# Eight-core sandwich block: norms that read PSUM instead of two SBUF tiles, a first norm that only centres, constants and rotary tables built on POOL, fused ends of norms, a new order

### What does this kernel compute?

```python
x = x + layernorm(attn(layernorm(x)))          # x: 16 samples x 256 tokens x 128, float32
x = x + layernorm(ffn(layernorm(x)))

def attn(x):      # one key/value head for 8 query heads of 64
    xn = layer_norm(x) * norm_g
    q, k, v = l2norm((xn @ Wq) * 16) * 4, l2norm(xn @ Wk) * 4, xn @ Wv
    return layer_norm(softmax(q @ k.T) @ v @ Wout) * out_norm_g

def ffn(x):       # 2 layers
    h = shift_token(x)                          # columns 64:128 come from the token before
    q, k, v = heads(h @ wqkv)                   # 8 heads of 64
    q, k = rotary_xpos(l2norm(q) * qs, l2norm(k) * ks)
    x = x + local_attention(q, k, v, window=64) @ wo
    h = layernorm(shift_token(x)) * lg + lb
    a, g = split(h @ w1 + b1)
    return x + (a * gelu(g)) @ w2 + b2
```

### What does the change do?

- The identity, the shift and the corner matrix are no longer loaded; POOL builds each by a memset and an affine_select before the other presets. Two constants of the first l2norm are no longer preset.
- The first norm only subtracts the mean; its factor 1/sigma cancels in the l2norm of q and k (whose floor is scaled by the variance instead), and ScalarE multiplies v by it when it copies v out of PSUM.
- The tables for the rotary embedding are filled by POOL, behind its first step of stream 0, and no longer by DVE.
- The norms between the first attention and the layers work in place in PSUM, and one operation scales and adds the residual. ScalarE copies the sum to SBUF, where the end of the kernel needs it.
- In a feed-forward layer ScalarE copies the half of the tile that is not shifted into PSUM. The norm then is one operation on both PSUM banks in place of one on SBUF and one on PSUM.
- The last norm centres while POOL works, and one operation then scales and adds.
- The order strings of all engines are new.

```diff
-FIRST_LOADS, ROTARY_LOADS, LAYER_LOADS, FFN_LOADS = 2, 8, 1 + DEPTH, 5 + 4 * DEPTH
+FIRST_LOADS, ROTARY_LOADS, LAYER_LOADS, FFN_LOADS = 2, 6, 1 + DEPTH, 5 + 4 * DEPTH
...
+        def summed_at(l, part):
+            return 2 * part_at(l, part) - 1
+
+        def entering(l):
+            return 2 * l + 1
+
+        BEFORE = 2
+        COPIES = 3
+
+        def tile_at(l):
+            return BEFORE + COPIES * l + 1
+
+        def early_at(l):
+            return BEFORE + COPIES * l + 2
+
+        def normed_at(l):
+            return BEFORE + COPIES * (l + 1)
+
...
-            load_x(0)
-            load_x(1)
-            load(ident[:, :], ident_c, s_id)
-            for i in range(2, STREAMS):
+            for i in range(STREAMS):
                 load_x(i)
...
-            load(shift[:, :], shift_c, s_lr)
-            load(corner[:, :], corner_c, s_lr)
...
-                    sp.dma_start(out[s, cols(t), :], x1[i][:, :]).then_inc(s_st, 16)
+                    sp.dma_start(out[s, cols(t), :], y[i][:, :]).then_inc(s_st, 16)
...
             pool.memset(halfpow[:, :], -0.5).then_inc(s_init, 1)
             pool.memset(ones[:, :], 1.0).then_inc(s_init, 1)
+            pool.wait_ge(s_init, 2)
+            for step, (tile, ahead) in enumerate(((ident, 0), (shift, 1), (corner, 1 - P))):
+                pool.memset(tile[:, :], 0.0).then_inc(s_const, 1)
+                pool.wait_ge(s_const, 2 * step + 1)
+                pool.affine_select(tile[:, :], tile[:, :], [[-1, P]], ALU.not_equal, 1.0, base=ahead,
+                                   channel_multiplier=1).then_inc(s_const, 1)
             for i in range(STREAMS):
-                pool.memset(ss1[i][:, 0:HEADS, 1], (1e-12 / SIM_SCALE) ** 2).then_inc(s_init, 1)
-                pool.memset(ss1[i][:, HEADS:HEADS + 1, 1], 1e-24).then_inc(s_init, 1)
                 pool.memset(ss[i][:, :, 1], 1e-24).then_inc(s_init, 1)
                 pool.memset(hid[i][:, NCH - 1, :], 1.0).then_inc(s_init, 1)
             for s in range(SAMPLES):
                 pool.memset(v1[s][:, :, DH], 1.0).then_inc(s_init, 1)
             pool.wait_ge(s_init, PRESETS)
 
+            def fill_rotary_tables():
+                pool.wait_ge(s_lr, 16 * ROTARY_LOADS)
+                for l in range(DEPTH):
+                    for part in range(2):
+                        qs = qks[:, l, part, :].unsqueeze(1).broadcast_to([P, TILES, DH])
+                        pool.tensor_tensor(tab[l][:, :, part, 0, :], rot[:, :, part, 0, :], qs, ALU.mult)
+
+                        for a in range(2):
+                            this, other = (slice(DH // 2 * x, DH // 2 * (x + 1)) for x in (a, 1 - a))
+                            ins = pool.tensor_tensor(tab[l][:, :, part, 1, this], rot[:, :, part, 1, this],
+                                                    qs[:, :, other], ALU.mult)
+                ins.then_inc(s_wd, 1)
+
...
                     for n in range(3):
                         yield
                         norm_rstd(n)
+                        if n == 0 and i == 0:
+                            yield
+                            fill_rotary_tables()
 
...
                         pool.tensor_tensor(t1[i][:, this], t1[i][:, this], t2[i][:, this],
-                                           ALU.add).then_inc(qk_rot[i], 1)
+                                           ALU.add).then_inc(rot_n[i], 1)
 
                     for part in (K, Q):
                         yield
                         rotary_sum(part)
                         yield
                         pool.wait_ge(rn_ready[i], 1 + part_at(l, part))
-                        pool.wait_ge(qk_rot[i], part_at(l, part))
+                        pool.wait_ge(rot_n[i], summed_at(l, part))
...
                     act.wait_ge(qkv_ps[i], 1)
                     act.activation(sq[i][:, INNER:INNER + DH], A[:, P:P + DH], square).then_inc(sq_ready[i], 1)
-                    act.activation(v1[s][:, t, 0:DH], A[:, P + DH:P + 2 * DH], copy).then_inc(kv_sb[i], 1)
+                    act.wait_ge(rstd_ready[i], 1)
+                    act.activation(v1[s][:, t, 0:DH], A[:, P + DH:P + 2 * DH], affine,
+                                   scale=rstd[i][:, 0:1]).then_inc(kv_sb[i], 1)
...
+                    yield
+                    act.wait_ge(h_ready[i], 1)
+                    act.activation(x1[i][:, :], B[:, 0:P], copy).then_inc(xT_sb[i], 1)
 
...
                 def layer_ffn(l):
                     yield
+                    act.wait_ge(h_ready[i], entering(l) + 1)
+                    act.activation(B[:, 0:64], hm[i][l][:, 0:64], copy).then_inc(xT_sb[i], 1)
+                    yield
...
-            def fill_rotary_tables():
-                dve.wait_ge(s_lr, 16 * ROTARY_LOADS)
...
+                def centred(at):
+                    dve.tensor_scalar(at, at, mv[i][:, 0:1], None, ALU.subtract).then_inc(own[i], 1)
+                    links[i] += 1
+
+                def scaled_onto(dst, src, base):
+                    dve.wait_ge(own[i], links[i])
+                    return dve.scalar_tensor_tensor(out=dst, in0=src, scalar=rstd[i][:, 0:1], in1=base,
+                                                    op0=ALU.mult, op1=ALU.add)
+
+                def normed_heads(n):
+                    dve.wait_ge(ao_ps[i], n)
+                    sums = heads_and_sums(ps[i])
+                    link(dve.reciprocal(rsm[i][:, :, :], sums[:, :, :, DH]))
+                    dve.tensor_tensor(o[i][:, 0:INNER].rearrange("p (a h d) -> p a h d", a=2, d=DH), sums[:, :, :, 0:DH],
+                                      rsm[i][:, :, :].unsqueeze(3).broadcast_to([P, 2, HEADS // 2, DH]),
+                                      ALU.mult).then_inc(ao_sb[i], 1)
+
                 def attention_block():
 
                     yield
                     dve.wait_ge(s_ld[i], 16)
                     stats(xin[i][:, :])
+                    dve.tensor_scalar(y[i][:, :], xin[i][:, :], mv[i][:, 0:1], None, ALU.subtract).then_inc(y_ready[i], 1)
                     variance(1.0 + EPS, EPS * EPS)
                     yield
-                    dve.wait_ge(rstd_ready[i], 1)
-                    normed(y[i][:, :], xin[i][:, :]).then_inc(y_ready[i], 1)
+                    dve.wait_ge(var_ready[i], 1)
+                    dve.tensor_scalar(ss1[i][:, 0:HEADS, 1], arg[i][:, :].broadcast_to([P, HEADS]), (1e-12 / SIM_SCALE) ** 2,
+                                      None, ALU.mult).then_inc(own[i], 1)
+                    dve.tensor_scalar(ss1[i][:, HEADS:HEADS + 1, 1], arg[i][:, :], 1e-24, None, ALU.mult).then_inc(own[i], 1)
+                    links[i] += 2
                     yield
                     dve.wait_ge(sq_ready[i], 2)
                     link(dve.tensor_reduce(ss1[i][:, :, 0], by_head(sq[i][:, 0:INNER + DH]), AX_X, ALU.add))
@@ -572,33 +619,29 @@
                         rn[i][:, 0:HEADS].unsqueeze(2).broadcast_to([P, HEADS, DH]), ALU.mult).then_inc(qk_n[i], 1)
 
                     yield
-                    dve.wait_ge(ao_ps[i], 1)
-                    sums = heads_and_sums(ps[i])
-                    link(dve.reciprocal(rsm[i][:, :, :], sums[:, :, :, DH]))
-                    dve.tensor_tensor(o[i][:, 0:INNER].rearrange("p (a h d) -> p a h d", a=2, d=DH), sums[:, :, :, 0:DH],
-                                      rsm[i][:, :, :].unsqueeze(3).broadcast_to([P, 2, HEADS // 2, DH]),
-                                      ALU.mult).then_inc(ao_sb[i], 1)
+                    normed_heads(1)
 
                     yield
                     dve.wait_ge(out_ps[i], 1)
                     dve.wait_ge(s_lr, 16 * ROTARY_LOADS)
                     pr = B[:, 0:P]
                     stats(pr)
+                    scaled = A[:, 0:P]
                     link(dve.tensor_scalar(arg[i][:, :], mv[i][:, 1:2], EPS, EPS, ALU.add, ALU.mult),
-                         dve.scalar_tensor_tensor(out=y[i][:, :], in0=pr, scalar=mv[i][:, 0:1],
+                         dve.scalar_tensor_tensor(out=scaled, in0=pr, scalar=mv[i][:, 0:1],
                                                   in1=outg[:, :], op0=ALU.subtract, op1=ALU.mult))
-                    stats(y[i][:, :])
+                    stats(scaled)
                     dve.tensor_tensor(arg[i][:, :], arg[i][:, :], mv[i][:, 1:2], ALU.add).then_inc(var_ready[i], 1)
+                    centred(scaled)
                     yield
                     dve.wait_ge(rstd_ready[i], 2)
-                    link(normed(y[i][:, :], y[i][:, :]))
-                    dve.tensor_tensor(x1[i][:, :], xin[i][:, :], y[i][:, :], ALU.add).then_inc(x1_ready[i], 1)
+                    scaled_onto(pr, scaled, xin[i][:, :]).then_inc(x1_ready[i], 1)
                     dve.wait_ge(x1_ready[i], 1)
-                    stats(x1[i][:, :])
+                    stats(pr)
                     variance()
                     yield
                     dve.wait_ge(rstd_ready[i], 3)
-                    normed(h[i][0][:, :], x1[i][:, :]).then_inc(h_ready[i], 1)
```

(75 more changed lines are left out.)

### Where does the old version spend its time?

The page is one execution under the profiler, slowest core; times in us unless marked ns, Lnnn a source line. Parts: engine busy times, 40 slices in busy tenths (PEclk is TensorE's granted clock), DMA queues, the critical chain, the costliest instruction groups (busy, mean ns, idle before and its releaser), DMA issues.

```text
span 143.0 us, 3584 instructions; the slowest of 8 cores (140.6 to 143.1 us)
## 1 busy us (share of the span) xinstructions
PE 127.3 (89%) x1336; PEld 91.2 (64%) x1336; DVE 100.1 (70%) x304; ACT 100.4 (70%) x317; POOL 67.6 (47%) x96
## 2 busy tenths in 40 slices
PE   4998789998999898699789999989999899999980
PEld 1354529856476565377678855857657477998970
DVE  1556525479998999978853889688399667137894
ACT  3136792457473579798599998856999999965620
POOL 4330000031285777699742068473479996513122
PEclk9999999999999999999999999999999999999997
DMA  2739994000000020000300000000000041000011
GB/s 85 201 96 295 299 281 82 9 0 7 0 5 0 0 63 15 0 0 7 73 0 7 0 2 0 0 5 0 0 0 5 0 108 45 0 5 0 2 37 37
DMA packets 8482, 6.33 MB, mean 44 GB/s; under 512 B 3173, under 2 KB 7185, under 8 KB 8465
## 3 DMA queue, kind: packets, MB, share of 16 engines
q1 hardware_dynamic: 8033, 5.78, 14.8%
q10 hardware_dynamic: 432, 0.33, 0.7%
HBM read 4.79 MB, written 0.26 MB: 35 GB/s over the span
## 4 chain that ended last, share of the span: by engine, by line
PE 60%; DVE 20%; ACT 9%; issue 3%; DMA 3%; POOL 2%; SPq 1%; POOLq 0%; ACTq 0%; DVEq 0%
PE ps L757 11%; PE ps L704 6%; PE ps L853 6%; PE ps L743 6%; PE ps L699 5%; PE ps L811 5%; PE ps L827 4%; DVE y L547 4%; PE ps L715 4%; PE ps L864 3%; DVE st L538 3%; DMA ident<-in_ident_dram 3%; PE ps L803 2%; ACT p L434 2%; DVE mv L539 2%
## 5 line engine op out<-in xcount | busy, mean ns | idle before, releaser
L335 POOL TENSOR_TENSOR rstd<-arg,halfpow 128x1 f32<-128x1 f32 x24 | 13.2, 552 | 57.8 <-DVE arg L542 34.7
L757 PE MATMUL ps<-wqkv_s,xTs 128*128 128x512 f32 x48 | 23.6, 604 | 0.0
L478 ACT ACTIVATE ta<-ps,nmax 128x128 f32<-128x128 f32 x64 | 22.8, 376 | 0.8 <-DVE nmax L634 0.7
L346 POOL TENSOR_TENSOR ta<-ta,tb 128x512 f32<-128x512 f32 x16 | 20.4, 1274 | 4.6 <-DVE tb L615 4.4
L356 POOL TENSOR_TENSOR ta<-ta,rn 128x512 f32<-128x512 f32 x16 | 16.7, 1043 | 6.3 <-ACT rn L407 5.1
L362 POOL TENSOR_TENSOR ta<-ta,rsm 128x512 f32<-128x512 f32 x16 | 16.7, 1046 | 3.5 <-DVE rsm L639 3.3
L478 ACT ACTIVATION_READ_ACCUMULATOR ta<-ps,nmax 128x1 f32 x64 | 13.8, 216 | 0.0
L455 ACT ACTIVATE tc<-ps 128x512 f32<-128x512 f32 x16 | 9.6, 600 | 5.0 <-PE ps L757 4.8
L853 PE MATMUL ps<-xT,w_s 128*128 128x128 f32 (+1 forms) x96 | 12.4, 278 | 0.2 <-ACT xT L494 0.2
L699 PE MATMUL ps<-ident,ta 128*128 128x128 f32 x84 | 12.3, 275 | 0.0
L634 DVE TENSOR_REDUCE nmax<-ps 128x4 f32<-128x512 f32 x16 | 10.8, 681 | 1.7 <-PE ps L803 1.6
(11 more groups left out here) (99 smaller groups left out, 276.6 us busy)
## 6 DMA issues: line engine op xcount, KB each, us to landing
wqkv_s<-in_L_ffn_wqkv_dram SPq DMA_DIRECT2D x2, 768.0 KB, 9.1
vm<-v SPq DMA_DIRECT2D x8, 128.0 KB, 2.4
w_s<-in_L_ffn_w_dram SPq DMA_DIRECT2D x1, 682.0 KB
wo_s<-in_L_ffn_wo_dram SPq DMA_DIRECT2D x1, 512.0 KB, 12.5
xin<-in_L_attn_x_dram SPq DMA_DIRECT2D x4, 64.0 KB, 3.6
wq_s<-in_L_attn_Wq_dram ACTq DMA_DIRECT2D x1, 256.0 KB, 3.3
wout_s<-in_L_attn_Wout_dram SPq DMA_DIRECT2D x1, 256.0 KB, 4.4
rot<-in_rot_dram SPq DMA_DIRECT2D x1, 256.0 KB, 5.9
```

The costliest lines, as they stand in the source:

```text
L335: pool.tensor_tensor(rstd[i][:, :], arg[i][:, :], halfpow[:, :], ALU.pow).then_inc(rstd_ready[i], 1)
L346: pool.tensor_tensor(t1[i][:, this], t1[i][:, this], t2[i][:, this], ALU.add).then_inc(qk_rot[i], 1)
L478: ins = act.activation(pb[i][:, e, c, :], bank[:, cols(c)], ACT.Exp, bias=nmax[i][:, e, c:c + 1], accum_out=psm[i][:, e, c:c + 1])
L757: pe.matmul(bank, xTs[s][l][:, cols(t)], wqkv_s[l][:, columns[part]], start=True, stop=True).then_inc(qkv_ps[i], 1)
```

### How fast was the old version?

| what | value |
|---|---|
| median time | 145.64 us |
| fastest time | 145.37 us |
| time of the profiled execution | 145.7 us |
| its span on the core shown (core 4) | 143.1 us |
| spans of the eight cores | 140.6 to 143.1 us |
| granted TensorE clock, mean of a core | 0.991 to 1.000 |
| busy, core 4: PE, DVE, ACT, POOL | 127.3, 100.1, 100.4, 67.6 us |

### What did the forecast say?

TensorE was taken to set the pace from the second microsecond to the last nine, so only its waits could shrink: 145.6 - 1.5 - 0.5 - 0.3 - 0.3 = 143.0 us, from 140.3 to 145.6 in 8 of 10 cases.

### What happened to the run time?

Change in run time: +6.4%.

| what | before | after |
|---|---|---|
| median time | 145.64 us of three executions, 151.72 us with the fourth | 154.73 us |
| times | 145.37, 145.64, 157.8, 157.94 us | 154.67, 154.68, 154.78, 154.78 us |
| ratio to before | | 1.0636, interval 1.0591 to 1.0682 |
| span of the core shown | 143.1 us | 152.8 us |
| PE busy, 1336 matmuls in both | 127.3 us | 143.7 us |

The account below looks back on a forecast made before the run.

Parts of the forecast that it names:

- PE's own work stays: Whole kernel: TensorE's work is unchanged, so less DVE work can only shorten PE's waits, about 2.5 and 2.3 us in two stretches.
- the sum: Whole kernel: 145.6 - 1.5 - 0.5 - 0.3 - 0.3 = 143.0 us.
- The start gives nearly nothing: Opening: later warm-up, ending near 7.6 us, when the second stream's transpose began; 0.3 us counted with a better stream order.
- DVE's relief: Norms, rotary tables, residual adds: DVE falls to about 90 us; PE waits shrink 1.5 us in 34 to 66, 0.5 elsewhere.
- ScalarE's twelve copies: Twelve more ScalarE copies, about 3 us, and a hop ahead of each feed-forward norm, limiting the gain elsewhere to 0.5 us.
- The end: Last chain of the kernel: one add of 292 ns leaves it, saving 0.3 us.
- The other side named: Constants take far more than 2 us and extra ScalarE steps hold PE in the second half: 146.5 us; no chance given.
- the price of that: Opening: six more POOL operations ahead of the presets make the warm-up two microseconds later, ending near 7.6 us.

Follow-up runs that it names:

- the kernel with the early wait: Changed kernel with two PE waits for idle POOL work, before stream 1's projections and before the first scores (second vanished): 143.21 us, ratio 0.9794.

### Why was the prediction wrong?

The prediction was 143.0 us, in 140.3 to 145.6; measured were 154.73 us, and a ratio of 1.0636.

**The main cause.** With the new opening the granted clock of two or more cores falls from 1.00 to 0.81 between 13 and 15 us, in most executions, and stays there to the end; such a core, and its execution, is called fallen here. The new opening starts the work behind POOL's constants and closes the longer pauses that PE had there, 0.7 and 0.8 us on the core shown. On the core shown PE was busy 127.3 us before and 143.7 us after, with the same 1336 matmuls; the matmuls of 512 columns of the layers' projections went from 604 to 707 ns. Three runs tie this to the opening. The opening alone, put into the kernel before, gave 158.97 us with every execution fallen. The changed kernel with the opening of before took 141.54 us with none fallen. And the changed kernel with 2.4 us of waiting put in ahead of the second stream's projections took 143.21 us with none fallen; the POOL work that made this wait, without the wait, left three executions of four fallen on another chip. So a long pause there keeps the clock up. That the short pauses of before (0.7 and 0.8 us) do so by themselves is likely and not shown: before, fewer pairs of neighbouring cores also ran both at full speed from the start, and only such pairs are known to have fallen. It is odds and not a rule: the changed kernel kept its clocks in two executions of four on a later chip, and the kernel before took near 158 us in two of four beside the result.

**The step that failed: "PE's own work stays".** It counted PE's work at the clock of the trace before, 1.00, as if no change of order could touch it. In columns the work did stay. In time it grew by 16.4 us, more than six times the gain that the sum held.

**"The start gives nearly nothing" was right in time and wrong as a risk.** The sum looked there for tenths of a microsecond, and with the clocks up it got no more. PE was busier from 12 to 26 us, 13.58 to 13.97 of 14 us on the cores read against 12.26 to 12.47 before, but its first projections also came later, at 7.8 to 8.3 us where they had begun at 6.6 to 7.9. Cores at full speed from the start came to the first scores at 14.3 to 15.4 us before and at 14.6 to 15.1 after. The opening alone in the kernel before left the cores that kept their clock at 141.1 to 143.8 us, no earlier than before. What the sum had at nothing was the clock: where it falls, it costs 13.4 us (154.75 beside 141.3 us on one chip). The trace before shows the pauses that went: 0.73 us ahead of the projections of the third stream, 0.83 us ahead of the first scores.

**What was right: DVE's relief, and where it pays.** The two half norms of a layer, 736 and 274 ns, became one operation of 408 ns (340 predicted), so eight pairs went from 8.1 to 3.3 us. All of DVE went from 100.1 to 92.6 us, where about 90 was predicted. On a core with its clock up, PE's idle time in 34 to 66 us went from 2.5 to 0.9 us: 1.6 us, where 1.5 was predicted. ScalarE's twelve copies took 1.8 + 1.1 = 2.9 us (3 predicted). The reading that DVE is held while POOL works on SBUF is borne out by the trace before. The three of the eight half norms with two SBUF inputs during which POOL stood still or began only a power of one column took 0.27 to 0.29 us, like those on PSUM. The other five began while POOL worked on a tile of 512 columns; they took 0.43 to 1.28 us and ended about 0.1 us behind POOL. Lines of the timeline before, core 4, of POOL and of DVE:

```profile
...
93.93 1.26 POOL L346 TENSOR_TENSOR ta<-ta,tb 128x512 f32<-128x512 f32 x1
...
94.00 1.28 DVE L547 SCALAR_TENSOR_TENSOR y<-hm,mv,rstd 128x64 f32<-128x64 f32 x1 [0.66 <-POOL rstd L335]
...
128.24 0.29 DVE L547 SCALAR_TENSOR_TENSOR y<-hm,mv,rstd 128x64 f32<-128x64 f32 x1 [0.66 <-POOL rstd L335]
...
```

The Trainium skill, page "SBUF — State Buffer", section "SBUF: two separate sides", says that a DVE operation with two SBUF inputs and a GpSimd operation that reads SBUF lock one port pair in turn; the trace agrees, with these durations, and with a mean of 736 against 274 ns for the same 64 columns.

**What was right in kind and too small.** With all clocks up, the changed kernel took 141.3 us beside 146.2 us of the kernel before on the same chip (medians of the executions with the clocks up): 4.9 us, where the sum had 2.6. The missing part does not lie in the opening: with the opening of before the kernel still gained 3.0% (0.9701), and the whole change gained 3.4%, measured on two chips and no further apart than the noise. It lies in the stretches outside 34 to 66 us. There PE's idle time fell from 0.88 to 0.28 us in 26 to 34, from 1.43 to 0.68 us in 66 to 92, and from 2.34 to 2.08 us in 92 to 124: 1.6 us, where 0.5 was predicted. The end, from PE's last matmul to the end of the span, went from 4.05 to 3.7 us, the 0.3 predicted. That makes 3.5 of the 3.8 us between the spans of the two traces compared (143.1 and 139.3 us); what makes up the rest of the 4.9 us is not shown.

**The other side named was the wrong one.** It had POOL's building of the constants and ScalarE's extra steps holding PE, at 146.5 us. The presets ended at 3.76 us instead of 2.07, about as predicted. The prediction took the price of that from one core, on which PE had stood idle for its input behind the warm-up; there the first projections came 0.4 us later, on another core 1.2 us, and by the first scores the closed pauses had made up for it.

**Could it have been seen?** Partly. One of the three times before that were known then was 157.8 us against 145.4 and 145.6, so a slower condition 8% away existed. The prediction does not name it, neither in its sum nor among its ways to another side, and leaves 0.06 for slower by over 2%; it should have stood there as a condition whose odds the change can move. The Trainium skill, page "TensorE: Matmul & The Clock Gate", section "Seeing it yourself", has a peak-current limiter that takes a die to 13/16 of the clock when three of its cores run dense matmuls. The traces agree in the level, 0.81, and in that it holds to the end.

### What carries over to other kernels?

Where a program keeps TensorE of all eight cores nearly full, a change that closes gaps has to be costed with the clock in hand: look for a slower group among the times before, and ask whether the change makes it likelier. Read the spans and granted clocks of all cores before any line of the slowest one, since two cores at 0.81 can hide a kernel that is 3% faster. If it is so, a wait ahead of the moment of the fall is cheap: with 2.4 us of waiting the kernel took 143.2 us and not 154.7, and 141.3 us is what it took without the wait where no core fell. Whether a shorter wait is enough was not shown.

### What did the runs show of the hardware?

- Granted clocks of 0.81 came on pairs of neighbouring cores, at 13.0 to 13.9 us of each core's own span in the trace after and by 15 us in two others, and stayed to the end of the work. 0.81 is neither of the two levels 1.2 and 2.4 GHz; 0.81 of 2.4 GHz is 1.9 GHz.
- The changed kernel fell in all six listed executions of the first comparison and in two of four on a later chip; its opening in the kernel before fell in six of six on one chip, and on another three pairs that met it at full speed kept their clocks. Odds from one chip, or one set of executions, are not those of the next.
- In 20 executions with that opening and no added wait of PE, 33 of 80 pairs fell, and not one of the 47 that kept their clock had both cores at full speed from the start, by their spans.
- In the trace after, core 1 reached full speed only near 13 us instead of 8 us; it kept its clock and was done in 139.2 us, 2.8 us after the earliest core of the same execution. Through those first microseconds the clock column reads 1.00 although 512 columns took 1061 ns and not 594: the durations tell it, the column doesn't.
- A pause has its own price. In the kernel with the early wait cores 5 and 7 had a granted clock of 0.5 (1.2 GHz) for a while after it and ended at 141.3 and 141.4 us, the others that were early at 139.6 or 139.7 us. Core 5:

```profile
...
9.00:13.00 4.00, 1.21 (x6) 0.66 (x5) 0.93 (x2) 0.71 (x2) 3.73 (x4) 1.00 0.72 200
13.00:15.00 2.00, 1.83 (x5) 0.93 (x4) 0.62 (x1) 1.94 (x9) 1.84 (x3) 0.69 0.94 298
15.00:17.00 2.00, 2.00 (x5) 1.10 (x4) 1.97 (x7) 1.15 (x5) 1.92 (x3) 0.50 0.91 287
17.00:19.00 2.00, 2.00 (x12) 1.16 (x10) 0.55 (x4) 0.94 (x5) 2.00 (x7) 0.95 0.99 242
...
```
